# The output projection of the attention layer as two matmuls of 64 output rows instead of four of 32

## The diff under test

The projection of one group was four matmuls: for each half e of the positions and each half of the 64 output channels, the 128 x 32 part of `wo` is loaded and 256 columns of `gated` are streamed into 32 partitions of `total_bank`. Now it is two: for each e the whole 128 x 64 `wo` is loaded and the same 256 columns are streamed into 64 partitions. Values, waits and the semaphore signal after the last matmul are the same.

```diff
                 if older:
                     pe.wait_ge(gated_ready, g - 1)
-                    for part in range(2):
-                        for e in range(2):
-                            own_rows = slice(e * C + part * HD, e * C + (part + 1) * HD)
-                            last = pe.matmul(total_bank[own_rows, 0:PAIR], wo[:, part * HD:(part + 1) * HD],
-                                             gated[:, e * PAIR:(e + 1) * PAIR], start=True, stop=True, skip_group_check=True)
+                    for e in range(2):
+                        last = pe.matmul(total_bank[e * C:(e + 1) * C, 0:PAIR], wo[:, :], gated[:, e * PAIR:(e + 1) * PAIR],
+                                         start=True, stop=True, skip_group_check=True)
                     last.then_inc(out_made, 1)
```

## The computation

```python
x = _layernorm(pair, gamma, beta)                       # pair = _gn(x), (1, 128, 128, 64)
q = (x @ Wq).reshape(B, L, L, N_HEAD, D_HID) * SCALING
k = (x @ Wk).reshape(B, L, L, N_HEAD, D_HID)
v = (x @ Wv).reshape(B, L, L, N_HEAD, D_HID)
bias = x @ Wb
gate = jax.nn.sigmoid(x @ Wg + bg)
attn = jnp.einsum('bijhd,bikhd->bijkh', q, k) + bias[:, None]
attn = jax.nn.softmax(attn, axis=-2)
out = jnp.einsum('bijkh,bikhd->bijhd', attn, v).reshape(B, L, L, N_HEAD * D_HID)
out = gate * out
return out @ Wo + bo                                    # Wo is 128 x 64
```

## The kernel as it stood

| | us |
|---|---|
| median of 3 runs | 1095.39 |
| lowest, highest | 1095.31, 1099.12 |
| the profiled execution's own time | 1095.31 |
| its span in the trace | 1093.4 |
| TensorE matmuls busy in the span | 1025.0 (94%), 8992 records |
| TensorE weight loads busy | 734.7 (67%), 8992 records |
| VectorE busy | 759.6 (69%) |
| ScalarE busy | 511.2 (47%) |
| GpSimd busy | 410.6 (38%) |

### Profiler output for the unedited kernel

The page is one execution under the profiler, slowest core; times in us unless marked ns, Lnnn a source line. Parts: engine busy times, 40 slices in busy tenths (PEclk is TensorE's granted clock), DMA queues, the critical chain, the costliest instruction groups (busy, mean ns, idle before and its releaser), DMA issues. The chain is left out here.

```text
span 1093.4 us, 24762 instructions
## 1 busy us (share of the span) xinstructions
PE 1025.0 (94%) x8992; PEld 734.7 (67%) x8992; DVE 759.6 (69%) x3657; ACT 511.2 (47%) x1101; POOL 410.6 (38%) x555
## 2 busy tenths in 40 slices
PE   5897999999999699779999999999999999999978
PEld 3435888888887243357777777777777777777743
DVE  2685999999998323456767676777767676767445
ACT  2475777777776100124343434344433434343346
POOL 0054666766666200011333323232323333232328
PEclk9898999999999699869999999999999999999979
DMA  9000000000000000000000000000000000000025
GB/s 178 2 0 2 3 3 2 3 3 2 3 3 2 1 1 1 10 1 2 1 1 1 2 1 1 1 1 1 1 1 1 1 1 1 1 1 1 1 58 174
DMA packets 14045, 13.00 MB, mean 12 GB/s; under 512 B 3300, under 2 KB 11748, under 8 KB 13924
## 3 DMA queue, kind: packets, MB, share of 16 engines
q1 hardware_dynamic: 12548, 10.84, 4.0%
q10 hardware_dynamic: 1376, 0.59, 0.3%
HBM read 5.14 MB, written 4.19 MB: 9 GB/s over the span
## 5 line engine op out<-in xcount | busy, mean ns | idle before, releaser
L1617 PE MATMUL quad<-theta,nat 128*128 128x512 f32 x512 | 240.8, 593 | 0.0
L738 POOL TENSOR_TENSOR nat<-nat,arena 128x512 f32<-128x512 f32 x128 | 131.6, 1050 | 49.7 <-DVE arena L793 49.7
L1625 PEld LDWEIGHTS quad<-flat 128*128 128x128 f32 x768 | 104.3, 190 | 46.9 <-ACT flat L1411 24.1
L1617 PEld LDWEIGHTS quad<-theta,nat 128*128 128x128 f32 x512 | 87.5, 191 | 61.7 <-issue 61.7
L1625 PE MATMUL quad<-flat 128*128 128x128 f32 x768 | 124.7, 285 | 2.1 <-ACT flat L1411 1.0
L793 DVE CUSTOM_DVE_ANT_0 nat<-quad,arena 128x128 f32<-128x128 f32 x512 | 112.7, 286 | 6.8 <-PE quad L881 6.8
L1411 ACT ACTIVATE flat<-quad 128x256 f32<-128x256 f32 x192 | 73.5, 383 | 74.4 <-PE quad L1625 57.9
L755 ACT ACTIVATE nat<-pair 128x512 f32<-128x512 f32 x128 | 69.6, 596 | 62.0 <-PE pair L889 62.0
L1368 POOL COPY img<-flat 64x256 f32<-64x256 f32 x63 | 25.2, 400 | 186.2 <-DVE nat L1526 171.7
L760 ACT ACTIVATE nat<-nat 128x512 f32<-128x512 f32 x128 | 77.0, 630 | 4.0 <-POOL nat L738 4.0
L1533 DVE MAX8 arena<-nat 128x8 f32<-128x128 f32 x128 | 27.9, 280 | 71.3 <-ACT nat L1447 71.3
(11 more groups left out here) (386 smaller groups left out, 2304.0 us busy)
## 6 DMA issues: line engine op xcount, KB each, us to landing
out<-nat SPq DMA_DIRECT2D x16, 256.0 KB, 2.0
flat<-img SPq DMA_DIRECT2D x2, 640.0 KB, 8.6
flat<-img SPq DMA_DIRECT2D x1, 512.0 KB, 4.9
const<-in_constants ACTq DMA_DIRECT2D x1, 400.5 KB, 3.2
flat<-img SPq DMA_DIRECT2D x1, 256.0 KB, 3.1
arena<-in_L_conv_Ws SPq DMA_DIRECT2D x1, 240.0 KB
nat<-in_x SPq DMA_DIRECT2D x4, 0.2 KB, 12.3
arena<-in_L_conv_Wq ACTq DMA_DIRECT2D x1, 32.0 KB, 6.5
```

Source lines behind the costliest of these rows:

```text
L738: pool.tensor_tensor(scored, scored, of_head(least[b], h).broadcast_to([128, ROWS, L]), ALU.subtract).then_inc(lowered, 1)
L1617: return pe.matmul(m.quad[:, n, :], vT[:, col(n)], m.theta[:, part, :], start=(part == 0), stop=False, skip_group_check=True)
L1625: last = pe.matmul(m.quad[:, row, place * C:(place + 2) * C], a8[g % 2][:, col(row)], zs[half][k % 2][:, n, :], start=False, stop=(k == 2) ...
```

## Timing with the edit

The edit cost 0.51% of the run time.

The kernel with two matmuls of 64 output rows took 1100.49 us (median of 11 runs, 1098.07 to 1104.43); the kernel before took 1095.31 us beside it (11 runs). The ratio is 1.0051, with a 95% interval of 1.0035 to 1.0068, which is 3.8 to 7.4 us; the two medians are 5.2 us apart. The profiled execution took 1099.39 us, with a span of 1097.3 us.

What follows compares the result with a forecast made beforehand. The prediction took TensorE to bound the attention loop, with VectorE close behind. 32 groups x (0.00 to +0.06) us gave 0 to +1.9 us, and the forecast was 1095.8 us, range 1093 to 1103 us.

Steps and rivals of the forecast that it cites:

- the slot: Attention loop, from the projection's first record to line 895: 0.46 us before, predicted to stay about 0.46 us.
- The feared doubling: Projection in the loop: the two halves do not overlap, adding 32 x 0.46 = 14.7 us, 1110 us; slower by over 0.5%: 0.19.
- The bound: Projection's two halves, judged from line 1696: 0.26 us per pair of 128 columns, at most 0.52 us per pair of 256.
- The likeliest case: Whole kernel: time within 0.5% of the kernel before, given a chance of 0.77.
- the case of half an overlap: Projection in the loop: the two halves overlap only partly, some 1102 us; slower by over 0.5% had 0.19.

## Review

### Why the prediction was right on the range and wrong on the slot

**The cause.** The change made the kernel 5.2 us slower (1100.49 against 1095.31 us) because it gave the output projection a tile width of its own. Its matmuls had used quarters of the array (128x32), like the weighing of the values behind them; now they use halves (128x64). At the new change of width TensorE did not load the next weights early, while matmuls were streaming: the first weight load of the weighing, which had come 0.22 us ahead of its matmul, started together with it after an "issue" wait of 0.39 us. From the first record of the projection to the first of the weighing it took 0.58 us instead of 0.46. Of the 0.12 us, 0.10 us lie between the projection's second pass and the weighing (0.32 against 0.22 us), at the change of width, and the rest inside the projection, whose weight loads of 64 columns take 134 ns each where those of 32 took 108. A step of the loop, in which TensorE is never idle, grew from 8.03 to 8.17 us, which gives 4.5 us for 32 steps; the remaining 0.7 us is within the interval of the measured difference (3.8 to 7.4 us). Two small matmuls of 8 streamed columns, put between projection and weighing in the kernel before, showed the price of the width: with 64 output rows they cost 11.7 us, with 32 output rows 1.9 us, which can't be told from zero.

The Trainium skill, TensorEngine Tiling (Array Packing), section Tiling Modes, states this as a rule: "Changing tiling mode (not just tile) drains the TensorE". The trace agrees: with the projection as one 64-wide matmul and two 32-wide ones on other columns of the array, the second width began only 0.58 us after the first, and the kernel took 1114.62 us against 1095.09.

Point by point:

- **That TensorE limits the loop, and that a longer hold-up there counts in full: right.** It was busy for 230.00 of 230 us in both kernels, and what a step took longer, times 32, gave 4.5 us for the change, 11.5 us for the small matmuls of 64 output rows and 17.9 us for the projection in mixed widths, where +5.2, +11.7 and +19.5 us were measured.
- **That two halves stream together as four quarters do: right.** The records of the projection were over 0.65 us after the first start, 0.64 us before. The feared doubling (some 1110 us) did not come.
- **That fewer records and weight loads bring nothing: right.** With half of the records the projection took as long as before (0.65 against 0.64 us), and from line 865 to the projection nothing moved (1.94 us in both).
- **That the slot behind the projection grows by 0.00 to 0.06 us: wrong, and this is the step that failed.** It grew by 0.12 to 0.13 us, and the step by 0.14 us. The bound came from a line of the third layer (1696) with eight 64-wide matmuls in a row, 1.03 us from its first record to the next line, which is 128x128. It was divided evenly over the four pairs and doubled for twice the columns. But those 1.03 us hold the cost of leaving the width once: the last two records of the line start at 607.20 and the next line at 607.41, 0.21 us later, and its weight load starts together with its matmul.

```profile
607.20 0.28 PE L1696 MATMUL pair<-nat 128*64 128x128 f32 x2
```

```profile
607.40 0.52 PEld L1625 LDWEIGHTS quad<-flat 128*128 128x128 f32 x4 [0.17 <-issue]
```

The seven passes ahead of that take 0.82 us (606.38 to 607.20), or 0.12 us each, so about 0.1 us of the 0.21 belongs to the change. Spread over four pairs it nearly vanished; in the projection it falls on a single pair. With half of the columns streamed the extra was still 0.13 us (0.37 against 0.24 us), so a cost per column was the wrong form.

- **That VectorE's addition and the summing behind it stay where they are: half right.** The addition still started 0.71 us after the projection (204.24 against 203.53), as before. The summing (line 903) moved from 1.33 to 1.48 us after the projection, by TensorE's own queue and not by that wait: the addition was over at 204.72, the summing started at 205.01.
- **The forecast.** 1095.8 us was said, and 1100.49 us measured, inside 1093 to 1103 us. The likeliest case was "within 0.5%"; the measured ratio, 1.0051 (1.0035 to 1.0068), lies on that bound and can't be put on one side of it. That the range held was luck: its upper end came from the case of half an overlap, which had the size (some 1102 us) but not the mechanism. The halves overlap fully, the neighbours do not.

The trace of the kernel before held a second hint. Two lines of the loop (881 and 865) had a wait of 0.2 us for "issue" ahead of their weight load in nearly every step, and both open a new tile shape; between lines of one shape (the gate projection and the value projection, both 64x128) the weights were loaded about 0.2 us ahead. Whether those 0.2 us waits cost time of their own was not tried.

### What to carry to other kernels

In a loop bound by TensorE, count the places where neighbouring matmuls use tiles of another shape, not only the matmuls: here one such place more, from 128x64 to 128x32, cost 0.12 to 0.13 us each time, with 128 streamed columns as with 256, and halving the number of matmuls gave nothing back. So where the line behind has narrow tiles, keep its width rather than make fewer, wider matmuls. Whether wider matmuls would be free beside lines of their own width was not tried. In a trace look at whether the weight load of a line starts ahead of its matmul or together with it, and read the cost of a shape next to the neighbours that it will have.

### What the runs showed that was not expected

- Disjoint columns do not help across widths: a 64-wide matmul on one half and 32-wide ones on the other ran one after the other, the second 0.58 us behind the first, where four 32-wide ones share a slot of 0.46 us. In that kernel the whole step took 0.56 us longer than before.
- Two matmuls of 8 streamed columns between the projection and the weighing cost 0.36 us a step (8.39 against 8.03 us) with another width than their neighbours, and 0.05 us (8.08 against 8.03 us) with the same width.
- The Trainium skill, TensorE: Matmul & The Clock Gate, section The mechanism, says that TensorE pulls a weight load ahead of matmuls in flight when it goes to a row group that doesn't conflict or to the background weight buffer. The traces agree within one width (0.22 us ahead at line 895 before the change), and show none of it across the new change of width (0.00 us ahead after it).
